# One block for attention, forward transform and filtering, with the transform's first groups among the attention's last steps

### What is the reference?

```python
x = x + conv(group_norm(x))                 # layer 0: involution, 7 x 7 taps, dilation 2
t = tokens(x)                               # (4, 4096, 128)
t = t + attention(layer_norm(t))            # windows of 64 tokens, 4 heads, causal
u = layer_norm(t)
# for each of 4 prefixes xi of u (1, 1/2, 1/4, 1/8 of the tokens):
Vf = rfft(phi, n=8192); Uf_p = rfft(xi, n=8192); Uf_m = rfft(xi * sgn, n=8192)
U_plus  = irfft(Vf * Uf_p); U_minus = irfft(Vf * Uf_m) * sgn      # 16 filters
si = einsum(U_plus, s, M_plus) + einsum(U_minus, s, M_minus)      # 16 matrices of 128 x 128 each
si = si + sum_i shift(xi, i) @ M_u[i]                             # 3 taps
t = t + weighted sum of the si by a hard one-hot gate
```

### What does the change do?

The block of the transform is merged into that of the attention: one program per engine runs through both, and the tiles that both need live together. `psR` and `psF` (the transform's rows and products) become two banks each of the attention's score tile `psS` in place of three; `psB`, the tap banks and the last stage's tiles lie on the attention's other banks, now one tile `psZT`. The filters are made in steps 2 to 5 in place of 3 to 6, the matrices are scaled and split during steps 2 to 5, and the filters' maximum is taken by halves at steps 4 and 6. The first filter loads are issued together, once the filter stores have landed. The ring of stored transform results has 7 places in place of 8. The order of the work on TensorE, ScalarE and VectorE after step 7 is written out:

```diff
+            psZT = ps("psZT", [P, 4, CH], st2)
+            psQ, psT, psG = psZT[:, 0], psZT[:, 1:3], psZT[:, 3]
+            MATRICES_AT = {2: (0, 1, 2), 3: (3, 4), 4: (5,), 5: (6, 7)}
+            HALVES_AT = {4: 0, 6: 1}
-            FIRST_FILTERS = 3
+            FIRST_FILTERS = 2
-            RING = 8
+            RING = 7
+            psR, psF, psB = psS[:, 0:2].rearrange("p s (i c) -> p s i c", i=TILES), psS[:, 2:4], psZT[:, 0]
...
 # SyncE
+                    sp.wait_ge(filt_out, 16 * 16)
+                    sp.wait_ge(f_rowmax, 1)
+                    for j in range(2):
+                        for h in range(LOADS):
+                            load_filters(sp, j, h)
                     for f in range(STEPS):
...
-                        if f in FIRST_LOADS:
-                            n = FIRST_LOADS.index(f)
-                            load_filters(sp, n // LOADS, n % LOADS)
...
 # TensorE
-                        if st.s == WAVE_AT:
-                            wave_turned()
+                        if st.s == ALL - 1:
+                            wave_turned(0)
+                            to_rows(0)
+                            to_rows(1)
...
+                    def to_rows(c):
+                        pe.wait_ge(s_out, ALL)
+                        pe.wait_ge(y_out, c + 1)
+                        if c >= 2:
+                            pe.wait_ge(normed_a, c - 1)
...
+                    def transform(f):
+                        c, d = f // DB, f % DB
+                        if d == 0:
+                            pe.wait_ge(normed_a, c + 1)
+                        if f == 1:
+                            pe.wait_ge(bins_read, 1)
+                        if f >= 2:
+                            pe.wait_ge(f_lo, f - 1)
+                        nc.tensor.matmul(psF[:, f % 2], fwd[:, d * P:(d + 1) * P], uT[:, c % PIECE_SLOTS], start=True, stop=True).then_inc(f_mm, 1)
+
-                    for i in range(-1, ALL + 3):
+                    for i in range(-1, ALL):
                         step(Step(i))
...
+                    largest_bin()
+                    turn(last_but_one, (0, 1))
+                    project(last_but_one)
+                    bin_scale()
+                    wave_turned(1)
+                    weigh(last_but_one, range(NPAIR))
+                    project(last_one)
+                    turn(last_one, (0, 1))
                     for c in range(GROUPS_N):
                         if c + 2 < GROUPS_N:
                             to_rows(c + 2)
-                        for d in range(DB):
-                            transform(DB * c + d)
+                        transform(DB * c)
+                        transform(DB * c + 1)
+                        if c == 0:
+                            weigh(last_one, range(NPAIR))
+                        transform(DB * c + 2)
+                        if c == 0:
+                            project(Step(ALL + 2))
                         to_columns(c)
...
                         if n == 2:
-                            pe.wait_ge(f_lo, STEPS)
-                            pe.wait_ge(ar_out, 1)
+                            pe.wait_ge(ar_out, 3)
...
 # ScalarE
+                    wave_out(0)
+                    weighed_out(last_but_one)
+                    turned_out(last_but_one)
+                    exponentials(last_but_one)
                     act.wait_ge(eps_ready, 1)
                     take_root(0)
+                    wave_out(1)
+                    weighed_out(last_one)
                     normalise(0)
                     take_root(1)
+                    turned_out(last_one)
                     for c in range(GROUPS_N):
                         high(DB * c)
                         if c + 1 < GROUPS_N:
                             normalise(c + 1)
                         high(DB * c + 1)
+                        if c == 0:
+                            weighed_out(Step(ALL + 2))
                         if c + 2 < GROUPS_N:
                             take_root(c + 2)
                         high(DB * c + 2)
                         columns_out(c)
-                        matrices_high(c)
...
 # VectorE
+                    shift(last_but_one)
+                    largest_of_all_bins()
                     count(0)
                     find(0)
+                    normalise(last_but_one)
+                    add_projection(last_but_one)
+                    read_largest_bin()
                     invert(0)
                     find_offset(0)
                     count(1)
                     find(1)
                     invert(1)
                     find_offset(1)
+                    add_projection(last_one)
                     for c in range(GROUPS_N):
...
-                        matrices_low(c)
+                        if c == 0:
+                            add_projection(Step(ALL + 2))
...
+                    scale_of_bins()
```

More of the change, by code:

```diff
@@ L1009, in program @@
         inv = sb("inv", [P, DB, SEG], on=stX)
+        SPAN = 16
+        CHUNKS = BINS // SPAN
+        SEGS = SEGS_N
+        XS = SPAN * SEGS
+        U = sb("U", [P, 2, SPAN, PIECE], F16, on=stX)
+        filt_room = sb("filt_room", [P, 2 * SPAN * SEGS * VK * 2], F16, on=stX)
+        F = filt_room[:].rearrange("p (s w z) -> p s w z", s=2, w=SPAN)
+        taps_ar = sb("taps_ar", [P, AR, P], on=stX)
+        xo = sb("xo", [P, HALF], on=stX)
+        side = sb("side", [P, HALF], on=stX)
         st2 = ExitStack()
@@ new lines, in load_pieces @@
+            def load_pieces(sp, j, h):
+                s, bins, first = j % 2, slice(h * HALF_SPAN, (h + 1) * HALF_SPAN), j * SPAN + h * HALF_SPAN
+                for par in range(2):
+                    row, at = par * 3 * PIECES, first * U_BIN + par * PIECE
+                    sp.dma_start(U[row:row + 2 * PIECES, s, bins],
+                                 bass.AP(ufreq.tensor, at, [[2 * PIECE, 2 * PIECES], [U_BIN, HALF_SPAN], [1, PIECE]])).then_inc(u_in[s][h], 16)
+                    sp.dma_start(U[row + 2 * PIECES:row + 3 * PIECES, s, bins],
+                                 bass.AP(ufreq.tensor, at, [[2 * PIECE, PIECES], [U_BIN, HALF_SPAN], [1, PIECE]])).then_inc(u_in[s][h], 16)
@@ new lines, in program, with tap_products, living @@
+            FIRST_TAPS = 3
+            def tap_products(bank, n):
+                for a in range(AR):
+                    lo = a + 2 * n * CH
+                    source = XN[:, 0, lo:lo + 2 * CH - 1:2] if a else side[:, n * CH:(n + 1) * CH]
+                    last = nc.tensor.matmul(bank, taps_ar[:, a], source, start=(a == 0), stop=(a == AR - 1), skip_group_check=True)
+                last.then_inc(ar_mm, 1)
+            def living(n0):
+                return max(e for e in range(NE) if n0 < HALF // 2 ** e)
@@ new lines, in taps_out @@
+            def taps_out(bank, n):
+                for h in range(CH // SEG):
+                    at = n * CH + h * SEG
+                    e = living(at)
+                    last = nc.vector.scalar_tensor_tensor(out=xo[:, at:at + SEG], in0=bank[:, h * SEG:(h + 1) * SEG],
+                                                          scalar=alive[:, e:e + 1], in1=xo[:, at:at + SEG], op0=ALU.mult, op1=ALU.add)
+                last.then_inc(ar_out, 1)
+            RING = 7
+            PIECE_SLOTS = 3
@@ new lines, in program, with carve3 @@
+            GROUP = 2 * PIECE
+            assert LATE >= SHARED // 2
+            room = [LATE]
+            def carve3(size):
+                a = room[0]
+                room[0] += size
+                assert room[0] <= SHARED
+                return shared[:, a:a + size]
+            uT = carve3(PIECE_SLOTS * GROUP).rearrange("p (s z) -> p s z", s=PIECE_SLOTS)
+            ut = carve3(RING * GROUP).bitcast(F16).rearrange("p (s h z) -> p s h z", s=RING, h=2)
+            fwd = wave[:, 1]
+            eps_u = sb("eps_u", [P, 1], on=st2)
@@ new lines, in program, with tiles @@
+            f_stored = [sem(f"f_stored{n}") for n in range(RING)]
+            GROUPS_N = PIECES // 2
+            STEPS = DB * GROUPS_N
+            base = B * NCH
+            def tiles(c):
+                return [(i // 2, i % 2) for i in range(TILES)]
+            Y = shared[:].bitcast(F16).rearrange("p (s h q z x) -> p s h q z x", s=2, h=2, q=2, z=2 * NK)
+            z_all = matrices[:].rearrange("p q j z -> p (q j z)")[:, 0:SEGS * DFT_N].rearrange("p (f w) -> p f w", f=SEGS)
+            zT = wave[:, 0:2]
@@ new lines, in program @@
+            slots_c = (psC[:, 0], psC[:, 1], psT4.rearrange("p a c -> p (a c)"))
+            SLOTS_C = len(slots_c)
+            UNITS = 8
+            PARTS = 8
+            PER = SPAN // (UNITS // 2)
+            COLS = SEGS * 2 * NK
+            c_mm = sem("c_mm")
+            y_hi = sem("y_hi")
+            y_lo = sem("y_lo")
+            m_used = sem("m_used")
+            z_out = sem("z_out")
+            t_mm = sem("t_mm")
+            t_out = sem("t_out")
+            inv_mm = sem("inv_mm")
```

(123 more changed lines are left out.)

606 lines of the change are left out of this document (215 added, 391 removed).

### Where does the old version spend its time?

The page is one execution under the profiler, slowest core; times in us unless marked ns, Lnnn a source line. Parts: engine busy times, 40 slices in busy tenths (PEclk is TensorE's granted clock), DMA queues, the critical chain, the costliest instruction groups (busy, mean ns, idle before and its releaser), DMA issues. The chain is left out here.

```text
span 536.8 us, 15533 instructions; the slowest of 8 cores (530.0 to 536.8 us)
## 1 busy us (share of the span) xinstructions
PE 424.2 (79%) x6127; PEld 324.4 (60%) x6127; DVE 350.2 (65%) x578; ACT 280.5 (52%) x437; POOL 147.7 (28%) x148
## 2 busy tenths in 40 slices
PE   0235887877774879996658777799999999999997
PEld 0124775756662445554444333368888888888876
DVE  4578385858597477658636885477777777777702
ACT  0243573757743465565316882466666666666612
POOL 7288167776410092122033553000000000000000
PEclk9995797999996699998757989669999999999999
DMA  6300041324100000999212998589887998771002
GB/s 164 104 4 1 9 146 50 121 82 121 44 5 1 22 1 23 284 276 304 64 59 70 211 239 213 140 159 173 168 170 167 178 169 177 174 169 23 1 0 79
DMA packets 50338, 61.25 MB, mean 114 GB/s; under 512 B 6650, under 2 KB 45148, under 8 KB 47964
## 3 DMA queue, kind: packets, MB, share of 16 engines
q1 hardware_dynamic: 50268, 60.27, 46.2%
HBM read 40.33 MB, written 19.92 MB: 112 GB/s over the span
## 5 line engine op out<-in xcount | busy, mean ns | idle before, releaser
L1811 PE MATMUL psZT<-shared,M 128*128 128x256 f16 x1152 | 141.7, 274 | 0.5 <-DVE shared L2034 0.5
L1811 PEld LDWEIGHTS psZT<-shared,M 128*128 128x128 f16 x1152 | 112.9, 98 | 15.5 <-issue 1.2
L2034 DVE SCALAR_TENSOR_TENSOR shared<-psC,scales,shared 128x1024 f16<-128x1024 f32 x64 | 81.2, 1280 | 36.9 <-ACT shared L1922 36.9
L1922 ACT ACTIVATE shared<-psC,scales 128x1024 f16<-128x1024 f32 x64 | 70.8, 1114 | 50.7 <-PE psC L1794 36.9
L2034 DVE SCALAR_TENSOR_TENSOR shared<-psZT,scales,shared 128x1024 f16<-128x1024 f32 x32 | 41.0, 1281 | 15.2 <-ACT shared L1922 15.1
L1922 ACT ACTIVATE shared<-psZT,scales 128x1024 f16<-128x1024 f32 x32 | 35.6, 1114 | 22.9 <-PE psZT L1794 17.1
L744 ACT ACTIVATE win<-psX 100x512 f32<-100x512 f32 x64 | 34.9, 593 | 22.6 <-PE psX L641 22.5
L1794 PE MATMUL psC<-F,U 96*128 96x256 f16 x256 | 40.7, 285 | 6.1 <-DMA U<-ufreq 5.5
L641 PE MATMUL psX<-weights,strip 128*100 128x128 f32 x256 | 37.6, 293 | 3.9 <-ACT win L744 2.1
L904 DVE COPY wide<-psW 100x1024 f32<-100x1024 f32 (+1 forms) x32 | 34.0, 1087 | 10.1 <-PE psW L625 8.8
L1134 POOL TENSOR_SCALAR_AFFINE_SELECT shared<-shared 64x1024 f32<-64x1024 f32 x16 | 18.7, 1171 | 76.8 <-ACT shared L1329 76.0
(11 more groups left out here) (239 smaller groups left out, 730.8 us busy)
## 6 DMA issues: line engine op xcount, KB each, us to landing
filt<-filt_sb SPq DMA_DIRECT2D x16, 768.0 KB, 8.2
F<-filt SPq DMA_DIRECT2D x48, 256.0 KB, 5.0
raw<-m_raw SPq DMA_DIRECT2D x16, 512.0 KB, 3.8
ufreq<-shared SPq DMA_DIRECT2D x48, 128.0 KB, 5.0
F<-filt SPq DMA_DIRECT2D x48, 128.0 KB, 4.4
U<-ufreq SPq DMA_DIRECT2D x48, 128.0 KB, 2.7
U<-ufreq SPq DMA_DIRECT2D x48, 64.0 KB, 2.8
X<-x SPq DMA_DIRECT2D x4, 512.0 KB, 7.5
```

The lines of the kernel that those rows point to most:

```text
L1811: last = nc.tensor.matmul(psZ[:, s, 0:2 * XS], M[:, mh, q, k * P:(k + 1) * P], Y[:, s, yh, q, 2 * k:2 * k + 2].rearrange("p r x -> p (r x) ...
L1922: nc.scalar.activation(dst, src, ACT.Copy, scale=scales[:, 0:1]).then_inc(y_hi, 1)
L2034: nc.vector.scalar_tensor_tensor(out=low, in0=src, scalar=scales[:, 0:1], in1=high, op0=ALU.mult, op1=ALU.subtract).then_inc(y_lo, 1)
```

### How fast was the old version?

| | before |
|---|---|
| time, median of 3 | 537.49 us (534.45 to 585.17) |
| the profiled execution: its own time | 538.36 us |
| its span (slowest core) | 536.8 us |
| busy PE / DVE / ACT / POOL | 424.2 / 350.2 / 280.5 / 147.7 us |
| in 230 to 240 us (attention): PE, DVE, ACT busy | 9.15, 7.24, 5.43 of 10 us |
| in 270 to 280 us (attention's end): PE, DVE, ACT busy; PE clock | 5.95, 3.95, 0.60 of 10 us; 0.50 |
| in 300 to 320 us (transform): PE, DVE, ACT busy | 15.06, 17.30, 16.50 of 20 us |
| in 400 to 500 us (matrix products): PE busy | 100.00 of 100 us |
| DMA share of time in 260 to 270 us / 300 to 320 us | 0.01 / 0.96 |
| the transform's groups 3 to 6 begin their statistics at | 297.82, 303.47, 308.80, 314.26 us |

### What did the forecast say?

The prediction took a chain of hand-overs between engines, none full, to bound the stretch from the last attention steps to the first filter product; 16 + 4 + 8 - 4 - 3 = 21 us, 537.5 to 516, 8 in 10 between 508 and 527.

### What happened to the run time?

Faster: a run takes 2.5% less time than it did.

The changed kernel takes 524.79 us (median of 4, 522.31 to 525.77) against 537.8 us: a ratio of 0.9751, with a 95% interval of 0.9720 to 0.9782. It is faster by 13 us, where 21 were forecast. The profiled execution's slowest core spans 523.8 us.

The account below looks back on a forecast made before the run.

Parts of the forecast that it names:

- The transform's start: Between the attention's last turn and first transform product: starting at about 268 instead of 284.08, 16 us earlier.
- The groups: Transform groups, 5.3 to 5.6 us apart: 4.8 to 4.9 without matrix parts, two banks taking back a little; 4 us won.
- the attention's last chunk inside the first group: First transform group: the last attention chunk's weighing and projection stand inside it, giving back 3 us.
- The tail: From last low part to first filter product: 9 us instead of 17.5 with filters loaded during the attention's end; 8 us won.
- Given back in the attention: Attention steps where VectorE was already busy: matrix parts and filter maxima added there, giving back 4 us.
- The way to the other side: Fuller VectorE lengthens four attention steps by 3 us each; first group, waiting on shared banks, eats 10 more; time near 540.

### Why was the prediction right in its direction and too large in its gain?

The main cause of the faster time is the overlap. Before, the last turn of the attention (the last eight products that turn a chunk) and the first transform product lay 18.4 us apart (median over the cores), a single file of weighing, projection, addition, statistics and scaling, each waiting for the one before. With the change, which runs the first groups' statistics among the attention's last chunks and leaves the last chunk's weighing and projection to the first group, they lie 2.5 us apart. With this overlap alone undone, and all else of the change kept, they lay 15.6 us apart and the kernel took 534.4 us, against 524.8 with the overlap and 537.5 to 538 before: some 10 of the 13 us.

Step by step, on the slowest core of both profiles (core 4 in each). The marks' differences add up to the 13 us between the spans:

- *The transform's start, 16 us forecast.* From the last turn to the first transform product 18.47 us became 2.56: 15.9 us, as forecast. But it did not start at 268 us as forecast; it started at 278.61, as the turn itself came later. Nor is all of the 15.9 the overlap, as the stretch was 15.6 us with the overlap undone. The other 2.8 us fit work of VectorE that the change moved elsewhere: the filters' second maximum and the scales made from it stood ahead of an addition, and the last projection waited for that addition. In the kernel before:

```profile
265.28 2.27 DVE L1484 TENSOR_REDUCE f_m<-filt_sb 96x1 f32<-96x2048 f16 x1
...
273.42 0.75 DVE L1428 SCALAR_TENSOR_TENSOR X<-psG,bproj,X 128x512 f32<-128x512 f32 x1
```

```profile
274.31 2.04 PE L1235 MATMUL psG<-shared,weights 128*128 128x512 f32 x2 [2.88 <-DVE X L1428]
```

- *The groups: 4 us won by taking the matrix parts out, 3 given back for the attention's last chunk inside the first group.* From the first transform product to the end of the last low part (the low half-precision part that VectorE makes of each transform product) 41.63 us became 40.96. The spacing of the groups became 4.95 us, just above the 4.8 to 4.9 forecast; the two terms together, 1 us forecast, measured 0.7. That is luck, as both were too large: with the last chunk kept out of the first group the stretch was 39.9 us (median, against 41.7 before and 40.8 with the change), so the groups won about 2 us and the last chunk cost about 1. What was not seen is how needed it was to take the matrix parts out: left in the groups of the changed kernel, with two banks instead of three, they made this stretch 51.6 us, and the kernel took 532.5 us.
- *The tail, from the last low part to the first filter product, 8 us forecast: mis-sized.* The low part at 319.73 us was taken for the last, as the chain of waits shows none behind it. The timeline of the kernel before has more of them, up to 325.7:

```profile
319.65 2.21 DVE L1976 TENSOR_TENSOR shared<-psZT,shared 128x512 f16<-128x512 f32 x3
...
323.84 1.87 DVE L1976 TENSOR_TENSOR shared<-psZT,shared 128x512 f16<-128x512 f32 x3
```

So the tail was 11.6 us and not 17.5, and it became 6.7: 4.8 us won. The floor is no longer the stores but eighteen tap products, 8 us of TensorE in the chain. With the filter loads put back among the stores the tail was 11.1 us and the kernel 528.0 us; that part of the change is worth about 3 us, and only together with the merged block. In the kernel before, the loads issued ahead of all stores gave 537.5 us, no gain: the tail was shorter, but ScalarE waited 7.3 us for late stores.
- *Given back in the attention, 4 us forecast for VectorE's added work: the largest miss.* From the first chunk's softmax maximum to the last turn 76.45 us became 85.22, 8.8 us more (medians over the cores: 76.5 and 83.1, so 6.6). The matrix parts, of which the forecast made most, are little of it: with them taken out again this stretch was only about 1 us shorter, no more than cores differ. The two maxima of the filters weigh more: with each cut from 2.27 to 0.37 us, it was 3.1 us shorter and the kernel took 521.4 us. One of them had stood in the attention's steps before, so what the change adds is the other. What the sum had at nothing is TensorE: it stops without a releaser, at places where the kernel before does not, and runs at a lower granted clock behind that. In the step from the fourth chunk's maximum to the fifth's, 11.2 us before, the one core that had neither took 13.3 us, and the others 14.2 to 17.4.
- *Not in the sum.* The attention began 1.7 us later in the profile after; five more profiles with the same code ahead put the beginning between 187.4 and 188.5 us (medians), the one before at 187.5, the one after at 190.1, so this is likely chance. Behind the first filter product the time fell by 2.1 us; no run was made to say why.

Added up on that core: 1.7 + 8.8 - 15.9 - 0.7 - 4.8 - 2.1 = -13.0 us, the difference between the spans of 523.8 and 536.8 us.

The way to the other side that was named, VectorE fuller in the attention and the first group waiting for the attention's leftovers, did occur in its first half, at 6.6 us (median) instead of 12, and only in part because of VectorE. The second half, 10 us, did not: the last chunk inside the first group cost the transform about 1 us.

### What carries over to other kernels?

Where two stages meet in a single file of short hand-overs, interleave the first statistics of the next with the last chunks of this one; it was worth 10 us here with no engine doing less. A transfer moved out of a crowded stretch gains only where the place it goes to has room: look for what it delays there. The same sixteen filter loads gained 3 us at the attention's end, where TensorE stopped while they ran, and nothing ahead of the transform's stores, where ScalarE waited 7.3 us for late stores. And do not take the last piece of a kind on the chain of waits for the last piece that runs: read the end of a stage from the timeline.

### What did the runs show of the hardware that was not expected?

TensorE stopped in the middle of a run of small products without a releaser (no engine and no transfer is named as the one it waited for), while the transfers were at their full share. In the changed kernel the weighing of the attention's last chunk but one stopped between its 27th and 28th product on six of eight cores, by 1.86 to 4.58 us, with the filter loads running. With the loads moved back among the transform's stores the DMA share at that place was 0.00 to 0.04 on core 0, and the weighing stopped on no core. In the kernel before no stop without a releaser of even 0.4 us is seen in the attention on any core. Four kernels load the filters at this point, and a stop of 1.4 us or more in that weighing is on 6 cores of the changed kernel, on 6 with the matrix parts back in the groups, on 2 with the maxima cut short and on 1 with the overlap undone. So the loads take part in it, and it also depends on what else falls into that moment.

Where the stops lie shows what they wait for. Counting every record of TensorE (weight loads, products and its queue's own), all 68 stops without a releaser of 0.85 us or more that the profiles of the five kernels with the merged block have in the attention stand at three places of its program, the same in all five, 1280 and 257 records apart; with the overlap undone the last of these is the 38th product of the weighing and no longer the 28th. And each ended 1.2 to 1.9 us after a 16 KB packet of the instruction queue had landed. On core 4 of the changed kernel such a packet began at 269.23 us and took 1.33 us, and TensorE stood from 268.43 to 271.91. So at these places TensorE waited for its next instructions. Why the packet was late there, and not at the ends of other blocks, no run shows. The Trainium skill's page "Runtime: NRT & Kernel Launch", in its section on instruction fetch mechanics, says that an engine's instructions come in blocks of 16 KiB, 256 of them, over a DMA queue of the sequencer's own, and that this is mostly hidden. The trace agrees with the blocks: 50 packets of that queue make 0.82 MB, for TensorE's 12,852 records, and of the two distances 1280 is five times 256 and 257 one more than it. It agrees with "mostly" too, as the kernel before shows no such stop in the attention; at the three places it was not hidden.

Such a stop can cost more than itself. Where TensorE was busy only 0.59 of 2 us, the granted clock then stood at 0.55 to 0.60 for 4 us, and a pair of products of 128x512 that took 1.12 us took 1.91. In the attention's step around it, 11.2 us before, a core with a stop of 0.92 us at a granted clock of 1.00 took 14.2 us, four cores at a mean clock of 0.89 to 0.90 took 15.6 to 16.4, and a core with neither took 13.3.
